# Side products of a fused attention and mixture-of-experts kernel moved into column tiles, and expert tokens transposed by VectorE

## The chip, the cores and the metric

The kernel runs on one core of a Trainium2 chip. The metric is the device time of one execution in microseconds (us). Three runs of the kernel before gave 609.39, 609.48 and 610.23 us; the median is 609.48 us.

## The reference

One transformer block without a residual split: the normalised input feeds an attention layer and a feed-forward layer, and both are added to x. x is 4 x 1024 x 128, float32.

```python
x = L0_attn_x
xn = _layernorm(x, axis=-1)
x = x + attn(xn) + ffn(xn)

def attn(x):                                   # 16 heads of 8, one shared key/value head
    q = (x @ Wq.T + bq) * HEAD_DIM ** -0.5
    k, v = split(x @ Wkv.T + bkv)              # 8 columns each
    qr = q.reshape(bsz, NUM_HEADS * tgt_len, HEAD_DIM)      # 16384 query rows a batch
    o = softmax(qr @ k.T) @ v
    return o.reshape(bsz, 16, tgt_len, 8).transpose(0, 2, 1, 3).reshape(bsz, tgt_len, 128) @ Wo.T + bo

def ffn(x):                                    # 8 experts, 2 a token, capacity 1280; 2 shared experts
    scores = softmax(x @ gate_w.T)
    topk_w, topk_idx = top_k(scores, 2)        # normalised, and zero beyond an expert's capacity
    eo = (silu(x @ we_gate[e].T) * (x @ we_up[e].T)) @ we_down[e].T
    y = sum over the two experts of topk_w * eo
    return y + silu(x @ ws_gate.T) * (x @ ws_up.T) @ ws_down.T
```

All weights and activations are float32; a float32 product on TensorE is two instructions a matmul, so counts of matmul instructions in the profile are twice those in the code.

## The kernel before, in words

**The main loop.** Attention is cut into 256 periods. In period u TensorE computes `scores(u + 1)`: four products that share the array by rows, each with 32 of the 128 rows (line 940). ScalarE turns each half of a period's scores into exponentials (line 500, 512 instructions of 128 x 1024). `weigh(u - 1)` multiplies the exponentials by the values (line 955): four products that share the array by columns, each with all 128 rows and 32 of the 128 columns, so that each writes 32 partitions of one bank. Every eighth period VectorE takes the finished output bank in `take_output` (lines 673 to 680).

**The side work.** Everything else on TensorE is a list of side tasks that all use one PSUM bank, `side`, in a fixed order. Each period has two half-slots: t = 2u, between `scores(u + 1)` and `weigh(u - 1)`, and t = 2u + 1, after `weigh(u - 1)`. `place_side_work` gives each task its half-slot ahead of time, from a list of tasks, from how many half-slots each holds (`HOLDS`: 3 for up, shared and y, 2 for down) and from a work rate. TensorE runs task t when its turn comes in the program, after VectorE has read the bank of the task before (`side_read`); the half-slots fix the order, not the time.

- `keys`, `query` (line 972): one product of 128 x 128 with 512 columns.
- `shared` (lines 983, 984): two products with 256 columns for the shared experts; ScalarE takes tanh (line 509), VectorE makes the hidden values (lines 685, 690).
- `y` (line 1008): eight products with 128 columns.
- `up n` (line 990): two products with 256 columns for unit n, 256 tokens of a routed expert; there are 40 units, five an expert. tanh and hidden values as for shared.
- `down n` (lines 997 and 1003): two products with 128 columns for unit n, and beside them two transposes of 128 x 128 that turn the tokens of unit n + 1. VectorE copies all 512 columns to `down_turn` (line 761): half is the result of unit n, half the turned tokens of unit n + 1. A task `("down", -1)` ahead of the first unit holds only the transposes (line 757), and the last down only the result (line 759).
- `norm` (line 1017): eight bfloat16 products with 256 columns in four column tiles, the same shape of the array as weigh.
- `mix`, `out` (lines 1029, 1035): at the end, a transpose and the output projection for each of 16 pairs of tiles.

**The tokens.** GpSimd scatters the normalised tokens to `slots_dram`, rows of 512 bytes, 1280 rows an expert (line 455). Once all have landed, SyncE loads experts 0 and 1 (`load_tokens`, line 322: one DMA each, 512-byte pieces, a token to a partition), and expert e + 2 after the fourth unit of expert e has been stored. SyncE's queue also carries the stores of results (line 362, waited for by the copy two units later), the expert weights and, twice in the routed stage, the 16 DMAs that place the queries of a batch (line 282).

**The end.** When all 40 results have landed, GpSimd gathers them back in 64 indirect DMAs, four a pair (line 468); VectorE adds them to `base` (line 697), adds the projection (line 789), and SyncE stores the pair.

Of the kernel before, what the change touches and what calls it, by code (L numbers as in the profile page):

```python
# [63 lines left out]
def place_side_work():  # L64
# [18 lines left out]
    routed = [("down", -1)]  # L83
# [46 lines left out]
GATED_AT = min(t for t in SIDE_AT if SIDE_AT[t] == ("gate", BATCHES - 1))  # L130
RANKED_AT = min(t for t in SIDE_AT if SIDE_AT[t] == ("rank",))
# [6 lines left out]
def program(nc, x, wq_t, bq, wkv_t, bkv, bk_rows, wo_t, bo, gate_t, we_gate_t, we_up_t, we_down_t,  # L138
# [6 lines left out]
    with ExitStack() as ctx:  # L145
# [71 lines left out]
        down_turn = sb("down_turn", [P, 2, 2 * UNIT])  # L217
# [6 lines left out]
        tokens = xs[:, 0:2 * SLOT_TILES, :].rearrange("p (k j) e -> p k j e", k=2)  # L224
# [34 lines left out]
        bias_added = sem("bias_added")  # L259
        tokens_in = [sem("tokens_in0"), sem("tokens_in1")]  # L260
# [27 lines left out]
        def _(sp):  # L288
# [32 lines left out]
            def load_tokens(e):  # L321
                sp.dma_start(tokens[:, e % 2, :, :],
                             slots_dram.rearrange("(n j p) e -> n p j e", j=SLOT_TILES, p=P)[e]).then_inc(tokens_in[e % 2], 16)
# [27 lines left out]
            for e in range(2):  # L351
                load_tokens(e)

            results_v = results_dram.rearrange("(n j p) e -> n p j e", j=2, p=P)
            for task in ORDER:
# [3 lines left out]
                elif kind == "down" and task[1] >= 0:  # L359
                    n = task[1]  # L360
                    sp.wait_ge(side_read, USE[task] + 1)
                    sp.dma_start(results_v[n], down_turn[:, n % 2, 0:UNIT].rearrange("p (j e) -> p j e", j=2)).then_inc(results_stored[n % 2], 16)
# [158 lines left out]
        def _(dve):  # L521
# [181 lines left out]

            def side_work(task):
# [46 lines left out]
                elif kind == "down":  # L751
# [79 lines left out]
            for u in range(PERIODS):  # L831
                for h in range(2):
# [63 lines left out]
        def _(pe):  # L896
# [61 lines left out]

            def side_matmuls(task):
# [9 lines left out]
                elif kind in ("keys", "query"):  # L969
                    _, b, h = task  # L970
                    at = b * TOKENS + h * BANK
                    nc.tensor.matmul(side, (wk if kind == "keys" else wq)[:, :], xn_t[:, at:at + BANK], start=True, stop=True).then_inc(side_written, 1)
# [6 lines left out]
                elif kind == "shared":  # L979
# [3 lines left out]
                    nc.tensor.matmul(side[:, 0:UNIT], wg[:, s, :], xn_t[:, at:at + UNIT], start=True, stop=True)  # L983
                    nc.tensor.matmul(side[:, UNIT:], wu[:, s, :], xn_t[:, at:at + UNIT], start=True, stop=True).then_inc(side_written, 1)  # L984
                elif kind == "up":
                    n = task[1]
                    e = n // UNITS_PER
                    pe.wait_ge(routed_w_in[e % 3], 3 * 16 * (e // 3 + 1))
                    for k in range(2):
                        last = nc.tensor.matmul(side[:, k * UNIT:(k + 1) * UNIT], routed_w[:, e % 3, k, :],  # L990
                                                down_turn[:, (n + 1) % 2, UNIT:2 * UNIT], start=True, stop=True)
                    last.then_inc(side_written, 1)
                elif kind == "down":
                    n = task[1]
                    if n >= 0:
                        for t in range(2):
                            last = nc.tensor.matmul(side[:, t * P:(t + 1) * P], routed_hid[:, n % 2, t * P:(t + 1) * P],  # L997
                                                    routed_w[:, (n // UNITS_PER) % 3, 2, :], start=True, stop=True)
                    if n + 1 < ROUTED_UNITS:
                        e, at = divmod(n + 1, UNITS_PER)  # L1000
                        pe.wait_ge(tokens_in[e % 2], 16 * (e // 2 + 1))
                        for t in range(2):
                            last = nc.tensor.transpose(side[:, UNIT + t * P:UNIT + (t + 1) * P], tokens[:, e % 2, 2 * at + t, :], ident[:, :])  # L1003
                    last.then_inc(side_written, 1)
                elif kind == "y":
                    for a in range(4):
                        for s in range(SHARED):
                            last = nc.tensor.matmul(side[:, a * P:(a + 1) * P], hid[:, task[2], s, a * P:(a + 1) * P], wd[:, s, :],
                                                    start=s == 0, stop=s == SHARED - 1)
# [21 lines left out]
                elif kind == "out":  # L1031
                    _, b, a = task
                    pair = b * 4 + a
                    for c in range(2):
                        last = nc.tensor.matmul(side[:, c * P:(c + 1) * P], ao_t[:, pair % 2, c * P:(c + 1) * P], wo[:, :], start=True, stop=True)
# [96 lines left out]
```

## Time and profile before

| what | value |
|---|---|
| median of the runs | 609.48 us |
| the profiled execution's own time | 611.23 us |
| its span, first to last instruction | 609.5 us |
| TensorE matmul busy | 557.0 us (91%), 3988 instructions |
| ScalarE busy | 516.2 us (85%), 592 instructions |
| VectorE busy | 257.3 us (42%), 641 instructions |
| GpSimd busy | 154.7 us (25%), 174 instructions |
| mean granted TensorE clock | 0.978 of full speed |

Busy times are unions of the recorded instructions of an engine; a matmul's end is modelled, and neighbours overlap, so a slot is best read from the start of one group to the start of the next. PE is TensorE's matmuls, PEld its weight loads, DVE VectorE, ACT ScalarE, POOL GpSimd, SP SyncE. A name with q (SPq) is that engine's queue of DMA issues.

### The profile page before, as it was taken

To read this page: it belongs to the slowest core of one execution; us is meant where nothing else is said; L and a number is where in the kernel's file an instruction comes from. 1 tells how busy PE (TensorE), PEld (TensorE's weight loads), DVE (VectorE), ACT (ScalarE), POOL (GpSimd) and SP (SyncE) were. 2 spreads that over 40 slices of the span, in tenths; PEclk is the share of its full clock that TensorE was granted. 3 is DMA by queue.
4 is the path that set the end of the run, shared out by engine and by line. 5 is a ranking of instruction groups with operands and counts; after the bars stand their busy time and mean duration, and the time that the engine had idled before them with its cause. 6 is when DMAs were issued, how large, how long until landed. Compare 5 with 4: busy or idle time off the path is not lost. (4 is left out here: it accounts for less than half of the span.)

```text
span 609.5 us, 10624 instructions
## 1 busy us (share of the span) xinstructions
PE 557.0 (91%) x3988; PEld 212.8 (35%) x3988; DVE 257.3 (42%) x641; ACT 516.2 (85%) x592; POOL 154.7 (25%) x174
## 2 busy tenths in 40 slices
PE   3599897999999999989999999999999999899992
PEld 2234232443444332333333333333343334233331
DVE  4973579333332435433223333632423332244443
ACT  2487776898888998989989998899999998899980
POOL 2200232777773000200000000200000000777773
PEclk9799998999999999999999999999999999999996
DMA  5398220942113000532020212332000000222332
GB/s 143 78 258 240 65 59 19 173 66 55 52 50 101 1 27 2 141 97 74 19 75 26 71 31 60 80 98 70 18 9 19 10 18 15 57 79 79 79 78 55
DMA packets 66774, 41.85 MB, mean 69 GB/s; under 512 B 15648, under 2 KB 62496, under 8 KB 66720
## 3 DMA queue, kind: packets, MB, share of 16 engines
q1 hardware_dynamic: 61808, 32.52, 20.9%
q0 software_dynamic: 4096, 8.40, 5.2%
q8 instruction: 33, 0.54, 0.4%
q10 hardware_dynamic: 816, 0.21, 0.2%
q14 instruction: 21, 0.17, 0.1%
HBM read 15.88 MB, written 16.84 MB: 54 GB/s over the span
## 5 line engine op out<-in xcount | busy, mean ns | idle before, releaser
L500 ACT ACTIVATE probs<-ps 128x1024 f32<-128x1024 f32 x512 | 491.2, 1032 | 51.5 <-PE ps L940 44.0
L955 PE MATMUL ps<-probs,v_sb 128*32 128x512 f32 x2048 | 276.1, 611 | 3.8 <-DVE o_turned L673 3.8
L940 PE MATMUL ps<-queries,keys 32*128 32x512 f32 x1024 | 131.6, 503 | 17.9 <-DVE keys L572 4.0
L940 PEld LDWEIGHTS ps<-queries,keys 32*128 32x128 f32 x1024 | 49.7, 184 | 194.3 <-ACT probs L500 166.9
L468 POOL DMA_INDIRECT xs<-results_dram,info x64 | 61.6, 962 | 148.1 <-issue 148.1
L685 DVE SCALAR_TENSOR_TENSOR gated<-tanh_sb,ps 128x256 f32<-128x256 f32 x72 | 30.3, 421 | 151.0 <-ACT tanh_sb L509 150.1
L455 POOL DMA_INDIRECT slots_dram<-xs,slot_idx x64 | 62.8, 981 | 30.5 <-issue 19.2
L955 PEld LDWEIGHTS ps<-probs,v_sb 128*32 128x32 f32 x2048 | 40.8, 108 | 68.6 <-issue 44.5
L441 POOL TENSOR_TENSOR q_sq<-q_rows 128x1024 bf16<-128x1024 f32 x4 | 8.1, 2027 | 207.7 <-DVE q_rows L730 193.1
L761 DVE COPY down_turn<-ps 128x512 f32<-128x512 f32 x39 | 27.0, 691 | 58.1 <-PE ps L1003 52.6
L990 PE MATMUL ps<-down_turn,routed_w 128*128 128x256 f32 x160 | 45.2, 405 | 1.5 <-DVE down_turn L761 1.5
L509 ACT ACTIVATE tanh_sb<-ps 128x256 f32<-128x256 f32 x72 | 28.2, 392 | 9.3 <-PE ps L984 3.5
L990 PEld LDWEIGHTS ps<-down_turn,routed_w 128*128 128x128 f32 x160 | 27.1, 189 | 25.3 <-issue 13.0
L673 DVE STREAM_TRANSPOSE o_turned<-ps 128x512 f32<-128x512 f32 x32 | 22.9, 716 | 22.5 <-PE ps L955 22.5
L997 PE MATMUL ps<-routed_w,routed_hid 128*128 128x128 f32 x160 | 28.5, 300 | 0.0
L997 PEld LDWEIGHTS ps<-routed_w,routed_hid 128*128 128x128 f32 x160 | 20.8, 190 | 21.6 <-issue 21.6
L983 PE MATMUL ps<-xn_t,wg 128*128 128x256 f32 x64 | 23.1, 444 | 2.6 <-DVE hid L690 2.6
L697 DVE SCALAR_TENSOR_TENSOR base<-xs,info,base 128x128 f32<-128x128 f32 x64 | 19.7, 349 | 11.5 <-DMA xs<-results_dram,info 10.9
L449 POOL TENSOR_TENSOR base<-base,bo_row 128x1024 f32<-128x1024 f32 x4 | 9.5, 2369 | 57.0 <-DMA base<-x 57.0
L780 DVE COPY xs<-ps 128x256 f32<-128x256 f32 x16 | 6.8, 425 | 33.3 <-PE ps L1029 33.3
L690 DVE SCALAR_TENSOR_TENSOR hid<-gated,ps 128x256 f32<-128x256 f32 x32 | 19.5, 610 | 1.1
L984 PE MATMUL ps<-xn_t,wu 128*128 128x256 f32 x64 | 19.0, 379 | 0.0
(138 smaller groups left out, 321.5 us busy)
## 6 DMA issues: line engine op xcount, KB each, us to landing
slots_dram<-zeros SPq DMA_DIRECT2D x1, 5120.0 KB, 18.9
xs<-slots_dram SPq DMA_DIRECT2D x8, 640.0 KB, 5.0
results_dram<-down_turn SPq DMA_DIRECT2D x40, 128.0 KB, 1.8
queries<-q_high SPq DMA_DIRECT2D x30, 128.0 KB, 2.6
queries<-q_low SPq DMA_DIRECT2D x30, 128.0 KB, 2.7
base<-x SPq DMA_DIRECT2D x64, 32.0 KB, 1.9
out<-out_sb SPq DMA_DIRECT2D x32, 64.0 KB
xs<-x SPq DMA_DIRECT2D x3, 512.0 KB, 5.4
```

The source lines that it names most:

```text
L455: nc.gpsimd.indirect_dma_start(slots_dram, bass.IndirectOffsetOnAxis(ap=slot_idx[:, k, j:j + 1], axis=0), xs[:, j, :], None, bounds_check= ...
L468: nc.gpsimd.indirect_dma_start(gathered[:, (pair % 2) * 4 + n, :], None, results_dram, bass.IndirectOffsetOnAxis(ap=idx[:, 2 * pair + c, 2 ...
L500: nc.scalar.activation(probs[:, to:to + 2, :], ps[:, s:s + 2, :], ACT.Exp, bias=-SHIFT).then_inc(exp_done, 1)
L509: nc.scalar.activation(tanh_sb[:, k % 2, :], side[:, 0:UNIT], ACT.Tanh, scale=0.5).then_inc(tanh_done, 1)
L673: nc.vector.transpose(o_turned[:, s % 2, :], ps[:, O_BANK, :]).then_inc(o_taken, 1)
L685: step(nc.vector.scalar_tensor_tensor(out=gated[:, k % 2, :], in0=tanh_sb[:, k % 2, :], scalar=1.0, in1=side[:, 0:UNIT], op0=ALU.add, op1= ...
L761: nc.vector.tensor_copy(down_turn[:, n % 2, :], side).then_inc(side_read, 1)
L940: last = nc.tensor.matmul(ps[:, (4 * u + g) % SCORE_BANKS, :], keys[rows, b % 2, c * P:(c + 1) * P], queries[rows, pair % 8, half * BANK:( ...
L955: last = nc.tensor.matmul(ps[32 * g:32 * g + 32, O_BANK, :], v_sb[:, b * TILES + c, :], probs[:, (4 * q + g) % RING, :], start=c == 0, sto ...
L983: nc.tensor.matmul(side[:, 0:UNIT], wg[:, s, :], xn_t[:, at:at + UNIT], start=True, stop=True)
L990: last = nc.tensor.matmul(side[:, k * UNIT:(k + 1) * UNIT], routed_w[:, e % 3, k, :], down_turn[:, (n + 1) % 2, UNIT:2 * UNIT], start=True ...
L997: last = nc.tensor.matmul(side[:, t * P:(t + 1) * P], routed_hid[:, n % 2, t * P:(t + 1) * P], routed_w[:, (n // UNITS_PER) % 3, 2, :], st ...
```

## The change

Two things are changed. Every side product except the transposes, the gates, rank and norm is issued as four column tiles of 32 columns each (`in_columns`). And the tokens of the routed experts are no longer turned on TensorE: SyncE loads them by quarters of the features, so that partitions 32q to 32q + 31 hold feature quarter q of the tokens, in pieces of 128 bytes, and VectorE's 32 x 32 block transpose then gives features on partitions. The task `("down", -1)` is gone, so all later side tasks take other half-slots.

```diff
-    routed = [("down", -1)]
+    routed = []
...
+TURNED_AT = min(t for t in SIDE_AT if SIDE_AT[t] == ("up", 0)) - 3
...
-            def load_tokens(e):
-                sp.dma_start(tokens[:, e % 2, :, :],
-                             slots_dram.rearrange("(n j p) e -> n p j e", j=SLOT_TILES, p=P)[e]).then_inc(tokens_in[e % 2], 16)
+            def load_tokens(e, first, last, of):
+                for q in range(4):
+                    sp.dma_start(tokens[32 * q:32 * q + 32, e % 2, 32 * first:32 * last].rearrange("p (j f) -> p j f", f=32),
+                                 slots_dram.rearrange("(n j i) (q f) -> n q i j f", n=ROUTED, i=32, q=4)[e, q, :, first:last]).then_inc(of, 16)
...
-            for e in range(2):
-                load_tokens(e)
+            load_tokens(0, 0, UNIT // 32, first_tokens_in)
+            load_tokens(0, UNIT // 32, CAPACITY // 32, tokens_in[0])
+            load_tokens(1, 0, CAPACITY // 32, tokens_in[1])
...
                     if at == UNITS_PER - 2 and e + 2 < ROUTED:
-                        load_tokens(e + 2)
+                        sp.wait_ge(tokens_turned, (e + 1) * UNITS_PER)
+                        load_tokens(e + 2, 0, CAPACITY // 32, tokens_in[e % 2])
...
+            def turn_tokens(n):
+                e, at = divmod(n, UNITS_PER)
+                if n == 0:
+                    dve.wait_ge(first_tokens_in, 4 * 16)
+                else:
+                    dve.wait_ge(tokens_in[e % 2], 4 * 16 * (e // 2 + 1))
+                if n >= 2:
+                    dve.wait_ge(side_written, USE["up", n - 2] + 1)
+                nc.vector.transpose(turned[:, n % 2, :], tokens[:, e % 2, at * UNIT:(at + 1) * UNIT]).then_inc(tokens_turned, 1)
...
-                    if n == -1:
-                        nc.vector.tensor_copy(down_turn[:, 1, UNIT:2 * UNIT], side[:, UNIT:2 * UNIT]).then_inc(side_read, 1)
-                    elif n == ROUTED_UNITS - 1:
-                        nc.vector.tensor_copy(down_turn[:, n % 2, 0:UNIT], side[:, 0:UNIT]).then_inc(side_read, 1)
-                    else:
-                        nc.vector.tensor_copy(down_turn[:, n % 2, :], side).then_inc(side_read, 1)
+                    nc.vector.tensor_copy(results[:, n % 2, :], side[:, 0:UNIT]).then_inc(side_read, 1)
+                    if n + 1 < ROUTED_UNITS:
+                        turn_tokens(n + 1)
...
+                    if t == TURNED_AT:
+                        turn_tokens(0)
...
+            def in_columns(dst, weights, moving, start=True, stop=True):
+                for g in range(4):
+                    last = nc.tensor.matmul(dst[32 * g:32 * g + 32, :], weights[:, 32 * g:32 * g + 32], moving, start=start, stop=stop)
+                return last
...
-                    nc.tensor.matmul(side[:, 0:UNIT], wg[:, s, :], xn_t[:, at:at + UNIT], start=True, stop=True)
-                    nc.tensor.matmul(side[:, UNIT:], wu[:, s, :], xn_t[:, at:at + UNIT], start=True, stop=True).then_inc(side_written, 1)
+                    in_columns(side[:, 0:UNIT], wg[:, s, :], xn_t[:, at:at + UNIT])
+                    in_columns(side[:, UNIT:], wu[:, s, :], xn_t[:, at:at + UNIT]).then_inc(side_written, 1)
...
                     pe.wait_ge(routed_w_in[e % 3], 3 * 16 * (e // 3 + 1))
+                    pe.wait_ge(tokens_turned, n + 1)
...
-                    if n >= 0:
-                        for t in range(2):
-                            last = nc.tensor.matmul(side[:, t * P:(t + 1) * P], routed_hid[:, n % 2, t * P:(t + 1) * P],
-                                                    routed_w[:, (n // UNITS_PER) % 3, 2, :], start=True, stop=True)
-                    if n + 1 < ROUTED_UNITS:
-                        e, at = divmod(n + 1, UNITS_PER)
-                        pe.wait_ge(tokens_in[e % 2], 16 * (e // 2 + 1))
-                        for t in range(2):
-                            last = nc.tensor.transpose(side[:, UNIT + t * P:UNIT + (t + 1) * P], tokens[:, e % 2, 2 * at + t, :], ident[:, :])
+                    for t in range(2):
+                        last = in_columns(side[:, t * P:(t + 1) * P], routed_hid[:, n % 2, t * P:(t + 1) * P],
+                                          routed_w[:, (n // UNITS_PER) % 3, 2, :])
```

The products of `keys`, `query`, `up`, `y` and `out` are rewritten with `in_columns` in the same way. A semaphore is still raised once, by the last tile.

## Rows read from the trace of the kernel before

**Rows 1.** Busy time by stretch: us, each engine, granted clock, DMA share, GB/s.
```profile
58.00:206.00 148.00, 139.40 (x975) 54.24 (x974) 69.56 (x153) 125.47 (x152) 76.01 (x70) 0.98 0.30 67
206.00:505.00 299.00, 290.46 (x2110) 109.71 (x2114) 109.75 (x217) 275.13 (x318) 8.86 (x4) 1.00 0.18 48
```

**Rows 2.** Timeline of TensorE's matmuls, 312 to 319 us: start, length, line, shape, count.
```profile
312.13 0.51 PE L940 MATMUL ps<-queries,keys 32*128 32x512 f32 x4
312.56 1.13 PE L990 MATMUL ps<-down_turn,routed_w 128*128 128x256 f32 x4
313.63 1.06 PE L955 MATMUL ps<-probs,v_sb 128*32 128x512 f32 x8
314.62 0.51 PE L940 MATMUL ps<-queries,keys 32*128 32x512 f32 x4
...
316.05 0.71 PE L997 MATMUL ps<-routed_w,routed_hid 128*128 128x128 f32 x4
...
316.91 0.51 PE L940 MATMUL ps<-queries,keys 32*128 32x512 f32 x4
...
318.55 0.51 PE L940 MATMUL ps<-queries,keys 32*128 32x512 f32 x4
```

**Rows 3.** Timeline of ScalarE, the same stretch.
```profile
313.73 0.38 ACT L509 ACTIVATE tanh_sb<-ps 128x256 f32<-128x256 f32 x1
314.01 3.11 ACT L500 ACTIVATE probs<-ps 128x1024 f32<-128x1024 f32 x3
317.47 2.86 ACT L500 ACTIVATE probs<-ps 128x1024 f32<-128x1024 f32 x3 [0.35 <-PE ps L940]
```

**Rows 4.** Groups by line: busy us, mean ns, idle time before and who ended it.
```profile
L500 ACT ACTIVATE probs<-ps 128x1024 f32<-128x1024 f32 x512 | 491.2, 1032 | 51.5 <-PE ps L940 44.0
...
L761 DVE COPY down_turn<-ps 128x512 f32<-128x512 f32 x39 | 27.0, 691 | 58.1 <-PE ps L1003 52.6 <-DMA results_dram<-down_turn 4.8
L673 DVE STREAM_TRANSPOSE o_turned<-ps 128x512 f32<-128x512 f32 x32 | 22.9, 716 | 22.5 <-PE ps L955 22.5
```

**Rows 5.** Timelines of VectorE and GpSimd at the end: last result copy, first and last gather.
```profile
516.46 0.42 DVE L759 COPY down_turn<-ps 128x256 f32<-128x256 f32 x1
...
519.50 1.01 POOL L468 DMA_INDIRECT xs<-results_dram,info  x1 [128.85 <-issue]
...
597.38 1.27 DVE L697 SCALAR_TENSOR_TENSOR base<-xs,info,base 128x128 f32<-128x128 f32 x4 [2.48 <-DMA xs<-results_dram,info]
...
599.31 0.95 POOL L468 DMA_INDIRECT xs<-results_dram,info  x1 [0.30 <-issue]
```

**Rows 6.** Timeline of TensorE around a norm task, matmuls and weight loads (PEld).
```profile
301.45 0.29 PE L1017 MATMUL ps<-q_sq,head_of_bf 128*32 128x256 bf16 x4
301.47 0.10 PEld L1017 LDWEIGHTS ps<-k_sq,group_of_bf 128*32 128x32 bf16 x4
301.57 0.28 PE L1017 MATMUL ps<-k_sq,group_of_bf 128*32 128x256 bf16 x4
...
301.68 1.03 PE L955 MATMUL ps<-probs,v_sb 128*32 128x512 f32 x8
```

**Rows 7.** Timeline of TensorE around a y task.
```profile
191.49 2.05 PE L1008 MATMUL ps<-wd,hid 128*128 128x128 f32 x16
193.47 0.51 PE L940 MATMUL ps<-queries,keys 32*128 32x512 f32 x4
```

**Rows 8.** DMA issues by tile: count, KB of each, median us from issue to landing.
```profile
xs<-slots_dram SPq DMA_DIRECT2D x8, 640.0 KB, 5.0
results_dram<-down_turn SPq DMA_DIRECT2D x40, 128.0 KB, 1.8
...
info_dram<-pack SPq DMA_DIRECT2D x1, 64.0 KB, 12.2
```

**Rows 9.** Timeline of SyncE's issues: the first two token loads.
```profile
186.21 1.05 SPq L322 DMA_DIRECT2D xs<-slots_dram  x2
```

**Rows 10.** Waits of VectorE: total us, times, longest.
```profile
DVE down_turn L761 <- DMA results_dram<-down_turn: 4.8, 1, 4.8
```

More of the change, by code:

```diff
@@ L216, in program @@
         routed_w = sb("routed_w", [P, 3, 3, P])
-        down_turn = sb("down_turn", [P, 2, 2 * UNIT])
+        results = sb("results", [P, 2, UNIT])
+        turned = sb("turned", [P, 2, UNIT])
         tanh_sb = sb("tanh_sb", [P, 2, UNIT])
@@ L223, in program @@
         key_high = q_high
-        tokens = xs[:, 0:2 * SLOT_TILES, :].rearrange("p (k j) e -> p k j e", k=2)
+        tokens = xs[:, 0:2 * SLOT_TILES, :].rearrange("p (k j) e -> p k (j e)", k=2)
         gathered = xs[:, 2 * SLOT_TILES:2 * SLOT_TILES + 8, :]
@@ L259, in program @@
         bias_added = sem("bias_added")
+        first_tokens_in, tokens_turned = sem("first_tokens_in"), sem("tokens_turned")
         tokens_in = [sem("tokens_in0"), sem("tokens_in1")]
@@ L361, in _ @@
                     sp.wait_ge(side_read, USE[task] + 1)
-                    sp.dma_start(results_v[n], down_turn[:, n % 2, 0:UNIT].rearrange("p (j e) -> p j e", j=2)).then_inc(results_stored[n % 2], 16)
+                    sp.dma_start(results_v[n], results[:, n % 2, :].rearrange("p (j e) -> p j e", j=2)).then_inc(results_stored[n % 2], 16)
                     e, at = divmod(n, UNITS_PER)
                     if at == UNITS_PER - 2 and e + 2 < ROUTED:
-                        load_tokens(e + 2)
+                        sp.wait_ge(tokens_turned, (e + 1) * UNITS_PER)
+                        load_tokens(e + 2, 0, CAPACITY // 32, tokens_in[e % 2])
                     if at == UNITS_PER - 1 and e + 3 < ROUTED:
@@ L971, in side_matmuls @@
                     at = b * TOKENS + h * BANK
-                    nc.tensor.matmul(side, (wk if kind == "keys" else wq)[:, :], xn_t[:, at:at + BANK], start=True, stop=True).then_inc(side_written, 1)
+                    in_columns(side, (wk if kind == "keys" else wq)[:, :], xn_t[:, at:at + BANK]).then_inc(side_written, 1)
                 elif kind == "rank":
@@ L988, in side_matmuls @@
                     pe.wait_ge(routed_w_in[e % 3], 3 * 16 * (e // 3 + 1))
+                    pe.wait_ge(tokens_turned, n + 1)
                     for k in range(2):
-                        last = nc.tensor.matmul(side[:, k * UNIT:(k + 1) * UNIT], routed_w[:, e % 3, k, :],
-                                                down_turn[:, (n + 1) % 2, UNIT:2 * UNIT], start=True, stop=True)
+                        last = in_columns(side[:, k * UNIT:(k + 1) * UNIT], routed_w[:, e % 3, k, :],
+                                          turned[:, n % 2, :])
                     last.then_inc(side_written, 1)
@@ L1007, in side_matmuls @@
                         for s in range(SHARED):
-                            last = nc.tensor.matmul(side[:, a * P:(a + 1) * P], hid[:, task[2], s, a * P:(a + 1) * P], wd[:, s, :],
-                                                    start=s == 0, stop=s == SHARED - 1)
+                            last = in_columns(side[:, a * P:(a + 1) * P], hid[:, task[2], s, a * P:(a + 1) * P], wd[:, s, :],
+                                              start=s == 0, stop=s == SHARED - 1)
                     last.then_inc(side_written, 1)
@@ L1034, in side_matmuls @@
                     for c in range(2):
-                        last = nc.tensor.matmul(side[:, c * P:(c + 1) * P], ao_t[:, pair % 2, c * P:(c + 1) * P], wo[:, :], start=True, stop=True)
+                        last = in_columns(side[:, c * P:(c + 1) * P], ao_t[:, pair % 2, c * P:(c + 1) * P], wo[:, :])
                     last.then_inc(side_written, 1)
```

## The prediction

> **What bounds the kernel now.** I read the busy times by stretch first. In the routed stage, 206 to 505 us, TensorE is busy for 290.5 of 299 us, 97%; in the stage of the shared experts, 58 to 206 us, for 139.4 of 148 [rows 1]. ScalarE comes close, but its busy time is an overcount: back to back, three exponentials take 2.86 us where one takes 1.03, so each further one adds (2.86 - 1.03) / 2 = 0.915 us, and a tanh put between two of them adds 314.01 - 313.73 = 0.28 [rows 3]. The groups by line say who waits: the exponentials stand idle for 51.5 us, 44.0 of them for scores [rows 4].
>
> The timeline of TensorE then gives each slot, from the start of one group to the start of the next [rows 2]. Scores take 312.56 - 312.13 = 0.43, weigh 314.62 - 313.63 = 0.99, an up 313.63 - 312.56 = 1.07, a down with its two transposes 316.91 - 316.05 = 0.86. Three periods with one up and one down start at 312.13, 314.62, 316.91 and 318.55: lengths 2.49 = 0.43 + 1.07 + 0.99, then 2.29 = 0.43 + 0.99 + 0.86 (rounded), and 1.64 without side work, 6.42 together. ScalarE would need 6 x 0.915 + 0.28 = 5.77. In the two periods with side work the end of TensorE's list ends last; the plain period of 1.64 is one round trip of scores, exponential, scores. So time taken off a side task is time taken off the cycle, until 5.77 is reached.
>
> The end hangs on the last result. Its copy ends at 516.46 + 0.42 = 516.88, the first gather starts 2.6 us later, at 519.50, the 64th at 599.31, a pace of 79.81 / 63 = 1.27 with no wait between them, and VectorE waits 2.48 us for one at 597.38 [rows 5]. The span ends at 609.5, 90.0 us after the first gather. The end moves with the last down; what the main loop saves after it is not counted.
>
> **Column tiles.** norm already is what the side products become: two groups of four column tiles with 256 columns beside a weigh. It adds 301.68 - 301.45 = 0.23 us, and the second group's weight loads start at 301.47, under the first group's products [rows 6]. That is 0.115 a group, 0.45 ns a column, in bfloat16. In float32 a column costs about twice that an instruction: weigh, 2 x 512 columns in each tile, takes 0.99, which is 0.97 ns with the change of shape to scores in it.
>
> An up in columns is two products of two instructions with 256 columns, 1024 columns a tile, exactly weigh's count. Upper end: four groups at 2 x 0.115 = 0.92. Lower end: two cycles a column at 2.4 GHz, the level that the granted clock of 1.00 in the routed stage stands for [rows 1], 0.853. I take 0.88, in the middle, so 1.07 - 0.88 = 0.19 saved. shared, keys and query stream the same 1024 columns from 128 rows: 0.19 each, a figure read on up. A down is half, 0.44, and its transposes go: 0.86 - 0.44 = 0.42 (0.40 to 0.43). y is 16 x 128 = 2048 columns, 1.76; it takes 193.47 - 191.49 = 1.98 now [rows 7], so 0.22 (0.14 to 0.27).
>
> The loads are the doubt here. *The Trainium skill, "TensorE: Matmul & The Clock Gate", section "Part 3: Packing small matmuls — row/col tiling", says that a weight load overlaps products in flight only where its row group differs, and a column tile holds all the rows. By that rule every group of four would first wait for its load.* The norm row shows the opposite at 301.47, but in bfloat16 and with 256 columns; it is the second rival.
>
> **The sum, up to the last down.** From the placing rule, worked through with the first entry of the routed list gone: before half-slot 152 there are 27 shared, 6 y and 4 keys or query, 27 x 0.19 + 6 x 0.22 + 4 x 0.19 = 7.2 us. After it 40 up, 40 down, 5 shared, 2 y and 8 keys or query: 7.6 + 16.8 + 0.95 + 0.4 + 1.5 = 27.3 us. In the cycle above the new lengths are 2.30, 1.87 and 1.64, 5.81 against ScalarE's 5.77. This just passes, and where a unit has more room than three periods ScalarE will hold it, so I count 90% of the 27.3: 24.6. Together 31.8.
>
> The last down moves from half-slot 433 to 430, 1.5 periods earlier in the list. At ScalarE's pace of 2 x 0.915 a period this is 2.75 us by which the gathers start earlier against the main loop. The gathers end later than the loop by the wait of 2.48 or more [rows 5], so I count it whole.
>
> **VectorE.** The copy of 512 columns, 0.69 [rows 4], becomes one of 256, 0.42 [rows 5], and a transpose of 128 x 256 from SBUF. No row shows that one: half of the 0.716 transpose from PSUM is 0.36, the whole is 0.72 [rows 4]; I take 0.42, like a copy of that size. From the end of a down to the turned tokens it is then 0.84 plus two starts, about 1.0, where it was 0.69. The next up comes two or three half-slots later, at the earliest behind one weigh and one scores, 0.99 + 0.43 = 1.42. That covers it, and still does at 0.72 (1.3). Behind VectorE's turn queue the output transposes of every eighth period, at worst 0.4 later; the down itself ends 0.42 earlier. I count nothing.
>
> **Tokens.** An expert's load is the same 640 KB in 5120 pieces of 128 bytes instead of 1280 of 512. Lower end: as now, 5.0 us. Upper end: a piece costs what it costs now, 4 x 5.0 = 20. Nearest row for many small pieces: 4096 pieces of 16 bytes from SBUF to memory take 12.2 [rows 8], which for 5120 is 15. I take 13. Four issues instead of one on SyncE cost its queue some 2 us an expert, and it waits most of the time. *The Trainium skill, "DMA: Bandwidth & Descriptors", section "Specifications", gives 512 bytes as the least transfer for line rate; at a quarter of the rate the load would be an estimated 20 us as well.* What is queued behind a load is the store of the fourth and fifth units. The load is issued behind the copy of an expert's fourth unit n; the store of n + 1 is waited for by the copy of n + 3, three units or 3 x 5.81 = 17.4 us later. Less 1.8 for the store itself [rows 8] and 0.6 for issuing, a load up to 15 us costs nothing.
>
> Two single costs remain. The first loads are issued at 186.21 [rows 9], when the scatter has landed, and the scatter doesn't speed up. Tokens of unit 0 need a fifth of one load and land by about 191, with five us to spare even when half-slot 149 comes 7 us earlier. The rest of expert 0 lands between 192 and 207, and unit 1 is turned behind down 0, at about 202: 0 to 5 us, I take 1. The stores that wait behind 16 query DMAs cost VectorE 4.8 us once now [rows 10]; with units closer together this happens again, perhaps twice, mostly covered: 0 to 3, I take 0.5.
>
> **The sum.** 31.8 + 2.75 - 1.5 = 33.0 us. The profiled execution took 611.23 us for a span of 609.5, so it would be 578.2 for a span of 576.5. The median, 609.48, lies 1.75 below the profiled execution; 609.48 - 33.0 = 576.5 us.
>
> **Rivals.**
>
> *Half of it.* The gap at a change of shape may belong to the fresh 128-row weights rather than to the shape, or VectorE's chain may hold the next up. Then only the transposes pay: a down goes from 0.86 to about 0.55, 40 x 0.31 = 12.4, plus 2.75: 594 us. For it: weigh loads weights already known 32 columns wide, the side tasks new ones. Against it: norm's weights are fresh too.
>
> *Loads exposed (slower).* If each group of four float32 tiles waits for its load, 0.10 us each by the load row [rows 6], there are 4 groups in each of 32 shared, 40 up and 40 down, 16 in each of 8 y, 2 in each of 12 keys or query: 600 groups, 60 us on the engine that sets the time. 576.5 + 60 = 636 us. It is slower than before from 33 / 600 = 0.055 us a group. For it: float32 loads, and down and y stream only 128 columns a group, 0.11 us. Against it: [rows 6]. If four tiles that read the same moving data ran one after the other it would be slower still; weigh's four tiles read different data.
>
> *Late tokens.* At 20 us a load, six later loads stall the copy by 5 us each: 576.5 + 30 = 606 us, and from 20.5 us nothing is gained. For it: pieces a quarter as long. Against it: the 12.2 row, of pieces far smaller still.
>
> *The change is bound by ScalarE at once.* If units have more slack than the cycle shown, three quarters of 27.3 pass: 581 us. This lies in the forecast's own range.
>
> **How the numbers follow.** Forecast, with its own range of 567 to 587: 0.66. Half of it, 587 to 599: 0.16. Late tokens, 599 to 608: 0.06. Loads exposed or tiles in sequence: 0.08. Better than 567, if all 34.5 pass and the main loop lags nowhere: 0.02. No difference: 0.02. The range of 566 to 597 leaves out the slow cases, the late tokens and the last part of the half case. A difference of 0.2%, 1.2 us, is about what a measurement can tell. Faster: 0.66 + 0.16 + 0.06 + 0.02 = 0.90; same 0.02; slower 0.08.
>
> **What would show it.** Column tiles right: up and shared slots of 0.85 to 0.92, down 0.43 to 0.46, y 1.7 to 1.85, and no start-to-start gap of 0.1 between groups of four. Pass-through right: three-period cycles of about 5.8, and idle time of the exponentials for scores well below 44. The end right: 90 us from the first gather, which starts near 486, to the end of the span. Tokens right: loads landing in 8 to 15 us and no new DMA wait of the result copy above 3 us. The prediction is wrong if column groups stand apart by a load, if the result copy waits for stores behind token loads in every expert, or if the main loop and not the gathers ends last by more than 2 us.

## The result and the profile after

The kernel after the change takes **583.47 us** (581.92 to 586.38, four runs) where the kernel before took 609.86 beside it: a ratio of 0.9565, with an interval of 0.952 to 0.961. That is 26.4 us faster, inside the range, and 7 us short of the 576.5 forecast. The profiled execution of after took 586.38 us, for a span of 584.6.

TensorE's timeline, start and length in us, line, tiles, shape and count, with the lines that answer to [rows 2] and [rows 7]:

```profile
187.28 1.93 PE L979 MATMUL ps<-wd,hid 128*32 128x128 f32 x64
189.15 0.51 PE L957 MATMUL ps<-queries,keys 32*128 32x512 f32 x4
...
300.11 1.07 PE L979 MATMUL ps<-turned,routed_w 128*32 128x256 f32 x16
301.00 1.04 PE L972 MATMUL ps<-probs,v_sb 128*32 128x512 f32 x8
...
309.63 0.51 PE L957 MATMUL ps<-queries,keys 32*128 32x512 f32 x4
310.07 1.06 PE L972 MATMUL ps<-probs,v_sb 128*32 128x512 f32 x8
310.95 1.05 PE L979 MATMUL ps<-turned,routed_w 128*32 128x256 f32 x16
311.93 0.51 PE L957 MATMUL ps<-queries,keys 32*128 32x512 f32 x4
312.37 1.07 PE L972 MATMUL ps<-probs,v_sb 128*32 128x512 f32 x8
313.56 0.51 PE L957 MATMUL ps<-queries,keys 32*128 32x512 f32 x4
314.00 0.64 PE L979 MATMUL ps<-routed_w,routed_hid 128*32 128x128 f32 x16
314.46 1.04 PE L972 MATMUL ps<-probs,v_sb 128*32 128x512 f32 x8
315.43 0.51 PE L957 MATMUL ps<-queries,keys 32*128 32x512 f32 x4
```

A down is 314.46 - 314.00 = 0.46, an up 301.00 - 300.11 = 0.89 in front of weigh and 311.93 - 310.95 = 0.98 in front of scores, where its end holds a change of shape, and y 189.15 - 187.28 = 1.87. A weigh in front of a side product has become shorter too, 310.95 - 310.07 = 0.88; in the kernel before it was 0.99 (252.44 to 253.43). Three periods with one up and one down take 315.43 - 309.63 = 5.80, where they took 6.42 and 5.81 was forecast. There is no start-to-start gap of a weight load.

Groups by line (busy us, mean ns, idle time before and who ended it; [rows 4]), VectorE's wait of the result copy (total, times, longest; [rows 10]), and token loads (count, KB, median us to landing; [rows 8]):

```profile
L507 ACT ACTIVATE probs<-ps 128x1024 f32<-128x1024 f32 x512 | 484.3, 1038 | 36.1 <-PE ps L957 34.3
...
L720 DVE STREAM_TRANSPOSE turned<-xs 128x256 f32<-128x256 f32 x40 | 17.4, 434 | 0.0
```
```profile
DVE results L774 <- DMA results_dram<-results: 11.0, 2, 5.7
```
```profile
xs<-slots_dram SPq DMA_DIRECT2D x28, 160.0 KB, 4.3
```

The exponentials wait 34.3 us for scores instead of 44.0. The wait of the result copy for its store has grown from 4.8 us, once, to 11.0, twice. The end, as in [rows 5], from VectorE's and GpSimd's timelines:

```profile
491.01 0.42 DVE L774 COPY results<-ps 128x256 f32<-128x256 f32 x1 [1.21 <-PE ps L979]
```
```profile
494.06 1.01 POOL L475 DMA_INDIRECT xs<-results_dram,info  x1 [118.68 <-issue]
...
573.78 0.95 POOL L475 DMA_INDIRECT xs<-results_dram,info  x1 [0.30 <-issue]
```

The last copy ends at 491.43 instead of 516.88, 25.45 earlier. The 64 gathers keep their pace, (573.78 - 494.06) / 63 = 1.27, and the span ends 90.5 us after the first of them, where it was 90.0. So the end hangs on the last result as before, and the missing 7 us are missing ahead of 491 us.

**Where they went.** SyncE's timeline of issues shows a store behind the query DMAs of batch 2; the others show who waits for it:

```profile
241.22 1.11 SPq L285 DMA_DIRECT2D queries<-q_high  x2
...
252.32 0.58 SPq L368 DMA_DIRECT2D results_dram<-results  x1
```
```profile
255.47 0.42 DVE L774 COPY results<-ps 128x256 f32<-128x256 f32 x1 [5.69 <-DMA results_dram<-results]
```
```profile
250.47 0.62 PE L979 MATMUL ps<-routed_w,routed_hid 128*32 128x128 f32 x16
...
256.39 1.93 PE L979 MATMUL ps<-turned,routed_w 128*32 128x256 f32 x16 [3.23 <-DVE turned L720]
258.07 1.96 PE L972 MATMUL ps<-probs,v_sb 128*32 128x512 f32 x8
```
```profile
258.38 0.39 ACT L516 ACTIVATE tanh_sb<-ps 128x256 f32<-128x256 f32 x1 [3.95 <-PE ps L979]
...
260.81 1.94 ACT L507 ACTIVATE probs<-ps 128x1024 f32<-128x1024 f32 x2 [1.14 <-PE ps L957]
```

The 16 query DMAs hold SyncE for 252.32 - 241.22 = 11.1 us. The result copy waits until its store, issued at 252.32, has landed; the turn of the next tokens stands behind the copy, the up behind the turn, scores behind the up. ScalarE, the engine that would set the pace, loses 3.95 + 1.14 = 5.1 us. The same happens with batch 3 (the store issued at 383.80, the copy at 387.52), where ScalarE loses 4.50 + 0.34 + 0.66 = 5.5 us. TensorE's clock falls behind each of these two idle stretches, in the windows of after (us, busy time of each engine, granted clock, DMA share, GB/s):

```profile
255.00:262.00 7.00, 5.61 (x40) 1.78 (x44) 1.62 (x4) 2.48 (x4) 0.00 (x0) 0.54 0.20 58
385.00:395.00 10.00, 6.56 (x56) 2.45 (x56) 1.84 (x5) 4.50 (x7) 0.00 (x0) 0.66 0.25 69
```

An up of 1.93 and a weigh of 1.96 beside 1.05 above are the level of 1.2 GHz. The wait in the kernel before [rows 10] was far cheaper, as its TensorE and its window show:

```profile
256.56 0.71 PE L997 MATMUL ps<-routed_w,routed_hid 128*128 128x128 f32 x4
...
261.45 1.13 PE L990 MATMUL ps<-down_turn,routed_w 128*128 128x256 f32 x4 [1.54 <-DVE down_turn L761]
```
```profile
254.00:266.00 12.00, 10.20 (x79) 3.97 (x77) 2.83 (x6) 9.90 (x13) 0.00 (x0) 1.00 0.69 185
```

There TensorE stood idle for 1.54 us and kept its 2.4 GHz; the up took 1.13 as always.

A smaller part is lost near 97 us, between keys and queries of batch 1. ScalarE's timeline of before, then of after:

```profile
95.41 1.94 ACT L500 ACTIVATE probs<-ps 128x1024 f32<-128x1024 f32 x2 [0.50 <-PE ps L940]
101.05 1.94 ACT L500 ACTIVATE probs<-ps 128x1024 f32<-128x1024 f32 x2 [3.71 <-PE ps L940]
```
```profile
94.21 1.94 ACT L507 ACTIVATE probs<-ps 128x1024 f32<-128x1024 f32 x2 [0.15 <-PE ps L957]
102.32 1.94 ACT L507 ACTIVATE probs<-ps 128x1024 f32<-128x1024 f32 x2 [6.17 <-PE ps L957]
```

After is 1.2 us ahead at 94 us and 1.3 behind at 102: 2.5 us are given back in one stall. TensorE's timelines, before and after, say for whom it waits: the second half of the queries can only start when VectorE has taken the first.

```profile
99.43 1.13 PE L972 MATMUL ps<-xn_t,wq 128*128 128x512 f32 x2 [3.08 <-DVE q_high L733]
```
```profile
99.60 1.94 PE L979 MATMUL ps<-xn_t,wq 128*32 128x512 f32 x8 [4.45 <-DVE q_high L751]
```

VectorE works through keys, routing and queries there from 85 to 105 us nearly without a pause in both kernels, and it gets to that point at the same time. A TensorE that arrives sooner waits longer. Part of the 2.5 us is the clock: behind 4.45 us of waiting this query product took 1.94, where it took 1.13 behind 3.08.

### The profile page after: what moved, and what is told of

Read it like the earlier page. It is cut to its first block and busy times, and to the rows that moved or that the text cites. A ratio compares the mean times of both kernels' runs of the same rounds, so it can differ in the third digit from the quotient of the medians.

```text
span 584.6 us, 14552 instructions
## 1 busy us (share of the span) xinstructions
PE 524.6 (90%) x5900; PEld 189.9 (32%) x5900; DVE 260.9 (45%) x680; ACT 504.6 (86%) x592; POOL 154.8 (26%) x174
## 5 line engine op out<-in xcount | busy, mean ns | idle before, releaser
L507 ACT ACTIVATE probs<-ps 128x1024 f32<-128x1024 f32 x512 | 484.3, 1038 | 36.1 <-PE ps L957 34.3
L972 PEld LDWEIGHTS ps<-probs,v_sb 128*32 128x32 f32 x2048 | 48.1, 109 | 54.2 <-issue 34.6
L979 PE MATMUL ps<-turned,routed_w 128*32 128x256 f32 x640 | 44.1, 394 | 7.0 <-DVE turned L720 7.0
L774 DVE COPY results<-ps 128x256 f32<-128x256 f32 x40 | 17.0, 424 | 60.3 <-PE ps L979 49.3
L680 DVE STREAM_TRANSPOSE o_turned<-ps 128x512 f32<-128x512 f32 x32 | 22.9, 716 | 26.4 <-PE ps L972 26.1
L979 PEld LDWEIGHTS ps<-turned,routed_w 128*32 128x32 f32 x640 | 19.6, 112 | 32.1 <-issue 13.2
L979 PE MATMUL ps<-routed_w,routed_hid 128*32 128x128 f32 x640 | 25.8, 280 | 0.0
L979 PE MATMUL ps<-xn_t,wg 128*32 128x256 f32 x256 | 20.5, 393 | 2.8 <-DVE hid L697 2.8
L979 PEld LDWEIGHTS ps<-routed_w,routed_hid 128*32 128x32 f32 x640 | 17.1, 111 | 16.7 <-issue 11.6
L979 PE MATMUL ps<-xn_t,wu 128*32 128x256 f32 x256 | 19.8, 381 | 0.0
L697 DVE SCALAR_TENSOR_TENSOR routed_hid<-gated,ps 128x256 f32<-128x256 f32 x40 | 16.8, 421 | 1.4
```

The lines of the kernel that those rows point to most:

```text
L507: nc.scalar.activation(probs[:, to:to + 2, :], ps[:, s:s + 2, :], ACT.Exp, bias=-SHIFT).then_inc(exp_done, 1)
L680: nc.vector.transpose(o_turned[:, s % 2, :], ps[:, O_BANK, :]).then_inc(o_taken, 1)
L697: nc.vector.scalar_tensor_tensor(out=to, in0=g, scalar=0.5, in1=up, op0=ALU.mult, op1=ALU.mult).then_inc(side_read, 1)
L774: nc.vector.tensor_copy(results[:, n % 2, :], side[:, 0:UNIT]).then_inc(side_read, 1)
L972: last = nc.tensor.matmul(ps[32 * g:32 * g + 32, O_BANK, :], v_sb[:, b * TILES + c, :], probs[:, (4 * q + g) % RING, :], start=c == 0, sto ...
L979: last = nc.tensor.matmul(dst[32 * g:32 * g + 32, :], weights[:, 32 * g:32 * g + 32], moving, start=start, stop=stop)
```

## The experiments

Each time stands beside the kernel before, measured on the same chip.

**The stores' place in the queue.** The theory is that the two result buffers are too few while the stores stand behind 16 query DMAs. Two kernels take the wait away in different ways. The first has four buffers:

```diff
-        results = sb("results", [P, 2, UNIT])
+        results = sb("results", [P, KEEP, UNIT])      # KEEP = 4
...
-                    if n >= 2:
-                        dve.wait_ge(results_stored[n % 2], 16 * (n // 2))
+                    if n >= KEEP:
+                        dve.wait_ge(results_stored[n % KEEP], 16 * (n // KEEP))
```

> The changed kernel with four result buffers instead of two, so that a result copy waits for the store four units back. First theory: the 6.5 us that the changed kernel is short of the forecast are the two waits of the result copy behind the query DMAs (5.7 and 5.3 us in its trace) and the half-rate clock behind them; with four buffers both go, the granted clock stays at 1.00 through the routed stage, and the time falls by 8 to 10 us to 573 to 576. Rival: the shortfall is spread over the routed stage, where ScalarE holds the units; then the waits are covered by slack and the time stays at 581 to 584.

Measured: **573.57 us**, ratio 0.9385 (0.936 to 0.941), 36.7 us faster than before and 9.9 than after (10.3, if each is compared by what it saves beside its own runs of the kernel before). The store is still issued behind the query DMAs, at 251.77 us, but no wait of the result copy for a store is left, nor the fall of the clock behind it:

```profile
250.00:260.00 10.00, 9.74 (x128) 3.61 (x120) 3.66 (x9) 10.00 (x14) 0.00 (x0) 1.00 0.52 138
```

The second keeps two buffers and lets GpSimd, idle there, issue the query DMAs of batches 2 and 3:

```diff
                 if kind == "query" and task[1] > 1 and task[2] == 1:
-                    move_queries(task[1])             # SyncE
...
             square_rows(1)
+            move_queries(2)                           # GpSimd
             square_rows(2)
+            move_queries(3)
```

> The changed kernel, two result buffers as it has, with the query DMAs of batches 2 and 3 issued by GpSimd instead of SyncE, so that no store of results is queued behind them. First theory, the result copy waits because its store stands behind these DMAs in SyncE's queue: both waits go without more buffers and the time falls like that of four buffers, to 573 to 577. Rival, the copy waits for its store because the DMA engines are busy with the queries whoever issues them, or four buffers helped by freeing something else: waits of 3 us or more remain and the time stays above 580.

Measured: **572.06 us**, ratio 0.9358 (0.931 to 0.941), 1 us below the range expected. The waits are gone here too, with two buffers. So the cause is the place behind the query DMAs, with only two buffers to bridge it: either half taken away is enough. This settles the larger part of the shortfall.

**The parts alone.** Column tiles alone: the kernel before, with the transposes left on TensorE and all side products through four column tiles.

```diff
-                            last = nc.tensor.matmul(side[:, t * P:(t + 1) * P], routed_hid[...], routed_w[...])
+                            last = in_columns(side[:, t * P:(t + 1) * P], routed_hid[...], routed_w[...])
                     if n + 1 < ROUTED_UNITS:
                         ...                           # the two transposes stay
```

> The kernel before with the side products in four column tiles; the tokens are still turned on TensorE beside down. First theory: 0.19 us for each shared, up, keys and query, 0.22 for each y, and nothing for down, whose transposes put the change of shape back into its slot: 32 x 0.19 + 40 x 0.19 + 12 x 0.19 + 8 x 0.22 = 17.7, so 591 to 594. Rival, the gap belongs to fresh weights and not to the shape of the array: slots as before and 607 to 610.

Measured: **595.4 us**, ratio 0.9745 (0.972 to 0.977), 1.4 us above the range expected. Its TensorE:

```profile
302.78 0.65 PE L962 MATMUL ps<-routed_w,routed_hid 128*32 128x128 f32 x16
303.35 0.44 PE L1009 MATMUL ps<-ident,xs 128*128 128x128 f32 x2
303.72 1.07 PE L955 MATMUL ps<-probs,v_sb 128*32 128x512 f32 x8
...
305.16 1.07 PE L962 MATMUL ps<-down_turn,routed_w 128*32 128x256 f32 x16
306.04 1.04 PE L955 MATMUL ps<-probs,v_sb 128*32 128x512 f32 x8
```

An up is 0.88 in front of weigh, as in the whole change (0.89). A down is 303.72 - 302.78 = 0.94, longer than the 0.86 of before: between the column tiles and the full-array transposes stands one more change of shape. Forty downs at 0.08 are 3.2 us; the expectation added up a saving of 17.7, and 14.9 was measured.

The loads by feature quarters and the turn on VectorE alone, with products over the full array:

```diff
             def in_columns(dst, weights, moving, start=True, stop=True):
-                for g in range(4):
-                    last = nc.tensor.matmul(dst[32 * g:32 * g + 32, :], weights[:, 32 * g:32 * g + 32], moving, ...)
-                return last
+                return nc.tensor.matmul(dst, weights, moving, start=start, stop=stop)
```

> The changed kernel with the side products as one product over the whole array again; tokens loaded by quarters and turned on VectorE. First theory: a down takes 0.64 instead of 0.86, 40 x 0.22 = 9, the earlier half-slot gives 2.75, and the waits behind the query DMAs take back up to 5: 597 to 603. Rival, VectorE's longer chain holds the next up: 604 to 610, with TensorE waiting for the turned tokens in most units.

Measured: **601.67 us**, ratio 0.985 (0.983 to 0.988), within the range expected.

```profile
301.93 1.13 PE L978 MATMUL ps<-turned,routed_w 128*128 128x256 f32 x4
302.99 0.51 PE L957 MATMUL ps<-queries,keys 32*128 32x512 f32 x4
...
305.06 0.71 PE L978 MATMUL ps<-routed_w,routed_hid 128*128 128x128 f32 x4
305.70 1.07 PE L972 MATMUL ps<-probs,v_sb 128*32 128x512 f32 x8
```

The up keeps its 1.06, the down falls to 0.64. So a down is 0.86 before, 0.94 with column tiles alone, 0.64 with the turn alone and 0.46 with both: the changes alone sum to a saving of 0.14, together they save 0.40. Singly the parts bring 14.9 and 8.6 us, 23.5 in sum; together 26.4 with both stalls, 36.7 without them. The 23.5 hold smaller stalls of the same kind: an up waits 2.19 us once with column tiles alone (at 255.19), and 1.33 and 2.13 with the turn alone (at 263.00 and 399.46). No run shows the parts singly without them.

**Is it the shape, or the shorter weight load?** A column group of 32 also loads faster than 128 columns. Two tiles of 64 change the shape against the full array, but don't match weigh's:

```diff
-                for g in range(4):
-                    last = nc.tensor.matmul(dst[32 * g:32 * g + 32, :], weights[:, 32 * g:32 * g + 32], moving, ...)
+                for g in range(2):
+                    last = nc.tensor.matmul(dst[64 * g:64 * g + 64, :], weights[:, 64 * g:64 * g + 64], moving, ...)
```

> The changed kernel with the side products in two column tiles of 64 columns instead of four of 32. First theory, what is saved is the change of shape between side products and weigh: two tiles of 64 are another shape than weigh's, so up slots go back from 0.89 to 1.00 or more and the time to 595 to 604. Rival, what is saved is the wait for the first load of 128 columns: a load of 64 columns waits half as long, up slots of 0.93 to 0.96 and 588 to 594.

Measured: **595.83 us**, ratio 0.9763 (0.973 to 0.980), 12 us slower than four tiles.

```profile
304.40 1.08 PE L979 MATMUL ps<-turned,routed_w 128*64 128x256 f32 x8
305.42 1.06 PE L972 MATMUL ps<-probs,v_sb 128*32 128x512 f32 x8
...
306.85 1.07 PE L972 MATMUL ps<-probs,v_sb 128*32 128x512 f32 x8
307.85 0.66 PE L979 MATMUL ps<-routed_w,routed_hid 128*64 128x128 f32 x8
```

An up ahead of weigh takes 305.42 - 304.40 = 1.02, against 1.07 over the full array [rows 2] and 0.89 in four tiles. A tile half as wide, with its shorter load, saves 0.05 while the shape still differs; from there to four tiles it is 0.13.

The weigh ahead of a side product tells more, as it is the same work with the same weights in every kernel. In front of two tiles of 64 it takes 307.85 - 306.85 = 1.00, in front of the full array 0.99 (309.63 to 310.62 with the turn alone), and in front of four tiles of 32, its own shape, 0.88. Half the width brings nothing there; the same shape brings 0.11. In front of scores, where the shape changes in each of these kernels, an up takes 1.06, 1.01 and 0.98 (full, 64, 32): narrower tiles with their shorter loads bring 0.08. So of the 0.18 that an up ahead of weigh saves, about 0.1 belongs to weigh's shape and the rest to the width.

The weight loads (PEld) differ as well. In after, the first loads of an up behind weigh run under weigh's products, 310.95 - 310.52 = 0.43 us ahead of its own:

```profile
310.52 0.13 PEld L979 LDWEIGHTS ps<-turned,routed_w 128*32 128x32 f32 x4 [0.30 <-issue]
```

With two tiles of 64 the first load behind a weigh starts at 307.84, over the full array at 310.62, each together with its products. Whether a change of shape is paid in these late loads or in something else, no run shows.

**VectorE's chain near 97 us.** Four buffers again, with keys and queries of batch 1 placed 16 half-slots later, so that they no longer meet the routing work:

```diff
-        fixed += [(2 * CHUNKS_A_BATCH // 4 * b - w, t) for w, t in (...)]
+        fixed += [(2 * CHUNKS_A_BATCH // 4 * b - w + (16 if b == 1 else 0), t) for w, t in (...)]
```

> Four result buffers, and the keys and queries of batch 1 placed 16 half-slots later, so that VectorE's steps that give the slots no longer stand between them. Theory: the wait of TensorE for the second query half (4.2 us) and the 6.0 us stall of the exponentials near 96 us go, and 2 to 4 us with them: 570 to 572. Rival: VectorE is late there because of its total work up to 104 us, and the stall comes back at another place: 573 to 575.

Measured: **568.59 us**, ratio 0.9301 (0.925 to 0.935), 5.0 us under four buffers alone (6.1, if each is compared by what it saves beside its own runs of the kernel before) and 1.4 below the range expected. The same stretch in the windows of after and of this kernel:

```profile
90.00:110.00 20.00, 15.41 (x132) 3.99 (x128) 17.20 (x38) 12.81 (x15) 7.76 (x7) 0.83 0.21 50
```
```profile
90.00:110.00 20.00, 18.55 (x228) 6.59 (x228) 14.46 (x36) 16.89 (x21) 11.43 (x11) 1.00 0.09 30
```

ScalarE, the fourth pair of numbers, is busy for 16.89 instead of 12.81 of 20 us, and TensorE keeps its clock. The whole stall is worth 5 to 6 us, of which the change had made 2.5 (above).

Late keys and GpSimd's issues at once, with two buffers:

```diff
-        fixed += [(2 * CHUNKS_A_BATCH // 4 * b - w, t) for w, t in (...)]
+        fixed += [(2 * CHUNKS_A_BATCH // 4 * b - w + (16 if b == 1 else 0), t) for w, t in (...)]
             square_rows(1)
+            move_queries(2)                           # GpSimd, no longer SyncE
```

> The kernel after the change, with its two result buffers, and both removals at once: the query transfers of batches 2 and 3 are issued by GpSimd, and the keys and queries of batch 1 stand 16 half-slots later. Theory: the two losses are separate ones, at half-slots 200 to 208 and 328 to 336 on the one hand and 48 to 64 on the other, so their gains add: late keys gave 5.0 us beside four buffers, and GpSimd's issues gave 11.4 against the kernel after the change, so 583.5 - 11.4 - 5.0 = 567 us, 565 to 569. Rival: late keys move work of GpSimd's (the squares of batch 1) onto the time in which it now issues transfers, or the two buffers stall the result copy for another reason once units come closer: 570 to 573, and VectorE's waits of the result copy for its store come back above 2 us.

Measured: **568.39 us**, ratio 0.9307 (0.929 to 0.933). The two losses lie apart and their cures nearly add, within the range expected: 583.47 - 568.39 = 15.1 us, where the single gains sum to 16.4. The number of buffers makes no difference once the stores have a free queue: the time can't be told apart from late keys with four buffers.

**Can the end come still earlier?** If the gathers set the end, results made earlier should shorten it. Four buffers, with a smaller cost of a down in the table WORK by which the units are placed, so that the last down stands at half-slot 406 instead of 430:

```diff
-        "up": 1.0, "down": 1.0, "mix": 0.4, "out": 0.6}
+        "up": 1.0, "down": 0.7, "mix": 0.4, "out": 0.6}
```

> Four result buffers, and the placing rule's cost of a down lowered from 1.0 to 0.7, which puts the last down at half-slot 406 instead of 430. Theory: the gathers start some 20 us earlier, no longer end last, and the main loop with its own tail sets the end, 3 to 7 us earlier: 567 to 571. Rival: in units of five half-slots TensorE is again the engine that ends last, the loop loses what the gathers give, and the time stays within 2 us of 573.5.

Measured: **574.34 us**, ratio 0.9388 (0.933 to 0.944): no gain over four buffers; the expectation missed and its rival held. GpSimd's and VectorE's timelines at the end:

```profile
542.23 0.95 POOL L476 DMA_INDIRECT xs<-results_dram,info  x1 [0.31 <-issue]
```
```profile
562.22 0.72 DVE L681 STREAM_TRANSPOSE o_turned<-ps 128x512 f32<-128x512 f32 x1 [11.98 <-PE ps L973]
```

The gathers now end 20 us before VectorE gets the output of the last weigh, for which it waits 12 us. The main loop has become the bound. The same with late keys:

> The later keys and the denser routed stage together, on four result buffers. If both gains are on one path and don't overlap: the sum of the two, 564 to 568. If the early stall only shifts the start of the scatter, and the gathers are no longer what ends last, the early gain passes to the end whole; if the main loop absorbs it, no better than the denser stage alone.

Measured: **569.32 us**, ratio 0.9309 (0.926 to 0.936), no better than late keys alone. The expectation missed in the same way: its last gather is issued at 538.63 us, and VectorE waits 11.98 us for the last weigh, until 558.11. With late keys alone VectorE turns the last output at 555.14 without a wait, and the last gather is issued at 555.58: there the two ends meet. Earlier results alone bring nothing more; an earlier end of the main loop alone was not run.

## Why the prediction was right, and where it was not

**Columns: right for up and down, too hopeful for y's own slot.** An up was forecast at 0.88 and takes 0.89 in front of weigh; a down 0.44, measured 0.46. y was forecast at 1.76 and takes 1.87 in front of scores: its own slot saves 0.11, less than the 0.14 to 0.27 forecast, and another 0.11 is saved in the weigh ahead of it, 187.28 - 186.40 = 0.88, where the prediction did not look. The rival of half the gain asked whether the gap belongs to fresh weights rather than to the shape. With two tiles of 64, whose weights are just as fresh, the weigh ahead of them is as long as ahead of the full array, so a good half of the gain needs weigh's own shape. The rival's price for a down without its transposes, about 0.55, was too low: with the turn alone it is 0.64.

**Loads: right.** The 16 products of an up take 0.89 us with their four groups of weights, which is about what 1024 columns were forecast to take; there is no room in it for four exposed loads of 0.1, and the rival of 636 us fell. *By the Trainium skill, "TensorE: Matmul & The Clock Gate", section "Part 3: Packing small matmuls — row/col tiling", a weight load overlaps products in flight only where its row group differs;* these groups and weigh's weights all hold the same rows, and the loads at 310.52 run under weigh's products, so the trace goes against that rule here.

**The cycle: right; passing it through: too cautious.** 5.80 against 5.81. I let 90% of the 27.3 us of the routed stage pass. Four buffers, free of store waits, gain 37.0 us in span; y at the same half-slot starts there at 186.87, 4.6 earlier than before [rows 7], so some 32.4 come behind it. 27.3, the 2.75 of the shorter list and the 1.7 that ScalarE no longer loses to the wait of before (its tanh at 262.62 us waits 1.71 for an up) give 31.8. So about all of it passed. This is a sum, and no run shows that share alone.

**Stage of the shared experts: too high.** Up to 7.2 us were forecast there, and 191.49 - 187.28 = 4.2 are reached at y in after. The step behind it took TensorE as the bound throughout; near 97 us it is VectorE. The 2.5 us lost there explain most of it, and late keys brings them back.

**Tokens: the mechanism harmless, the size too high.** I took 13 us a load. Four DMAs of 160 KB, issued over some 3.2 us, land in a median of 4.3 each, so a load lands in an estimated 7.5. *The Trainium skill, "DMA: Bandwidth & Descriptors", section "Specifications", puts the least transfer for line rate at 512 bytes;* pieces of 128 bytes cost an estimated 7.5 us here against 5.0 [rows 8], and not the 20 that a quarter of the rate would give by estimate, and the rival of late tokens fell.

**VectorE's turn: right.** 0.43 a transpose beside the 0.42 taken. In the whole kernel TensorE waits 7.0 us for turned tokens, and 3.23 + 3.50 of these stand behind the two late stores.

**Stores behind the query DMAs: the step that failed.** The prediction saw the place, and that it might happen twice: "mostly covered: 0 to 3, I take 0.5". Measured, 9.9 us come back with four buffers, and the result copy's waits of 5.7 and 5.3 us are above the 3 us that the prediction had set as the limit for a new one. The mistake was to take the cover of before for that of after. The queue of 16 DMAs doesn't get shorter when units do: it held the store for 257.25 - 246.94 = 10.3 us before, and holds it for 11.1 and 383.80 - 373.65 = 10.2 now. From the start of the down to that of the next up it was 261.45 - 256.56 = 4.89 us before, and 256.39 - 250.47 = 5.92 now, while the work between the two had shrunk: TensorE's idle time rose from 1.54 to 3.23 us. About 0.8 of this is the longer queue. At batch 3 the kernel before still had cover to spare: its copies stood at 391.80, 398.77 and 404.55, and none waited for a store. And at 3.23 a second price came on top, which the prediction had not put in: TensorE's clock fell, and an up and a weigh took 1.9 us each instead of 1.05.

**The end: right.** The gathers follow the last result at the same pace, and the span ends 90 us behind the first. It holds as long as the main loop ends sooner; with denser units it doesn't.

The account in us: 33.0 forecast; plus 2.7 if all of the routed stage passed, plus 1.7 for the wait of before; minus 2.5 for VectorE's chain; minus 9.9 for the two stalls, of which 0.5 was in the sum. This leaves 25.5, and 26.4 was measured; the last 0.9 lies within the interval of the measurement, which is some 3 us either way, and is assigned to nothing. The forecast was 4.4 us too cautious in two terms and 11.9 too hopeful in two others; that these partly cancel, so that the time came within 7 us, is luck.

## What to carry to other kernels

When a stage is made shorter, go through every queue that doesn't shrink with it, and work out the wait from the new period: what you save uncovers a wait that the longer period had covered. Give TensorE's small products the tile shape of the large ones between which they stand, and change all of them: with the transposes left in the old shape, a down got longer, 0.94 instead of 0.86. If TensorE idles for some us in such a wait, reckon with a slower clock behind it as well.

## What the hardware showed

**The clock behind a short wait.** TensorE kept 2.4 GHz through an idle stretch of 1.54 us in before; behind stretches of 3.23 and 3.50 us in after the records show 1.2 GHz for the next products. Behind 3.08 us in before, near 97 us, the first product still took 1.13 (above) and the weigh after it, at 100.92, 1.93. Shorter waits fell on both sides: behind 2.13 us with two tiles an up took 1.97 (at 395.32), behind 2.13 with the turn alone 1.47 and the weigh after it 1.94 (at 399.46 and 401.58), while behind 2.19 with column tiles alone an up and the weigh after it took 1.07 as always (at 255.19). So the length of the wait alone does not decide it, and no run varied that length alone.

**VectorE and GpSimd on one path.** At 90.7 us in after, GpSimd adds a row, and VectorE combines two operands of one element a partition:

```profile
90.71 2.38 POOL L456 TENSOR_TENSOR base<-base,bo_row 128x1024 f32<-128x1024 f32 x1 [4.94 <-DMA base<-x]
```
```profile
90.74 2.36 DVE L568 TENSOR_TENSOR key_sum<-key_sum 128x1 f32<-128x1 f32 x1
```

The small instruction starts just behind the large one and ends with it; with four buffers it takes 0.16 us, where it runs before GpSimd's add, and the instruction behind it, at 90.90, takes 2.75 instead of 0.76. *The Trainium skill, "SBUF — State Buffer", section "SBUF: two separate sides", tells of a port pair that the two engines share and that one holds for a whole instruction;* the trace agrees. Kernels before and after both pay these 2.2 us (in before a copy of 64 elements a partition takes 2.36 us at 89.32, beside an add from 89.26 on) in the stretch that holds TensorE near 97 us, so they explain no difference between the two.
